# Output weights split during attention, and projection, norm and rounding of neighbouring token tiles interleaved

## What was changed

The output weights and the bias row are loaded and split late in attention (steps 906 to 986), on ScalarE (high part) and VectorE (low part), into the buffers of the even head pairs, which are free by then. The first attention slices are loaded before attention ends. The bias is added by two matmuls of each tile from a high and a low row. In the third stage the row sum, the normalisation, the scaling and the copy of the transposes move to ScalarE; VectorE's program interleaves tile t with tile t-1, TensorE transposes tile t-2 behind the projection of tile t, and the transposes have two PSUM buffers. Slices are asked for a pair of tiles ahead. The fourth stage keeps its program; some of its buffers lie at other addresses.

```diff
+            OW_AT = [906 + 10 * c for c in range(NCH + 1)]
 # SyncE, end of attention
-                    for b in range(27, NB):
+                    for b in range(27, 30):
                         store_block(b)
+                    sp.wait_ge(og_stored.sem, 32 * 30)
+                    for i in range(2):
+                        for pl in range(2):
+                            osl0_in.up(sp.dma_start(
+                                out=osl[pl][i][:].rearrange("p (c t) -> p c t", t=256),
+                                in_=d_o[pl][:, i * 256:(i + 1) * 256]
+                                .rearrange("(c p) t -> p c t", p=128)), 16)
+                    for b in range(30, NB):
+                        store_block(b)
 # ScalarE and VectorE, attention
+                    def out_weight_hi(c):
+                        act.wait_ge(ow_in[c % 2].sem, 16 * (c // 2 + 1))
+                        if c < NCH:
+                            owhi_ready.up(act.activation(owp[0][:, c * E:(c + 1) * E],
+                                                         ow32[c % 2][:], AF.Copy))
...
+                    def out_weight_lo(c):
+                        dve.wait_ge(owhi_ready.sem, c + 1)
+                        if c < NCH:
+                            owlo_ready.up(dve.tensor_tensor(
+                                owp[1][:, c * E:(c + 1) * E], ow32[c % 2][:],
+                                owp[0][:, c * E:(c + 1) * E], op=AL.subtract))
...
 # GpSimd, attention
+                    def load_ow(c):
+                        if c < 2:
+                            pool.wait_ge(av_mm.sem, 7 * NIT)
+                        else:
+                            pool.wait_ge(owlo_ready.sem, c - 1)
...
+                        for c in range(NCH + 1):
+                            if it == (902 if c < 2 else OW_AT[c - 2] + 1):
+                                load_ow(c)
 # TensorE, third stage
-                    pe.wait_ge(owp_ready.sem, 16)
+                    def project(t):
...
+                        for oh in range(2):
+                            pe.matmul(o_ps5[par][:, oh * 512:(oh + 1) * 512], selob[:],
+                                      ob[:, oh * 512:(oh + 1) * 512], start=True, stop=False)
...
+                    for t in range(NTT + 2):
+                        if t < NTT:
+                            project(t)
+                        if t >= 2:
+                            turn(t - 2)
 # ScalarE, third stage
+                    def moments(t):
...
+                        xsum_ready.up(act.activation(sjunk[:], xp_t[par][:], AF.Copy,
+                                                     accum_out=sS[par][:]))
+                        act.wait_ge(xsum_ready.sem, 2 * t + 1)
+                        xsum_ready.up(act.activation(sjunk[:], xp_t[par][:], AF.Square,
+                                                     accum_out=sQ[par][:]))
+                    def scale(t):
+                        act.wait_ge(q2_ready.sem, t + 1)
+                        h2_scaled.up(act.activation(h2[t % 2][:], h2[t % 2][:], AF.Copy,
+                                                    scale=sB[t % 2][:]))
+                    def normalise(t):
...
+                        h2_norm.up(act.activation(h2[par][:], xp_t[par][:], AF.Identity,
+                                                  scale=sR[par][:], bias=sN[par][:]))
+                    def turned(t):
+                        act.wait_ge(kq2_T.sem, t + 1)
+                        kq2T_out.up(act.activation(kq2T[:, t * E:(t + 1) * E], t_ps5[t % 2][:],
+                                                   AF.Copy))
+                    for t in range(NTT + 2):
+                        if t < NTT:
+                            moments(t)
+                        if 1 <= t <= NTT:
+                            scale(t - 1)
+                        if t < NTT:
+                            normalise(t)
+                        if t >= 2:
+                            turned(t - 2)
 # VectorE, third stage
+                    for t in range(NTT + 1):
+                        if t < NTT:
+                            residual(t)
+                        if t >= 1:
+                            modulate(t - 1)
+                        if t < NTT:
+                            variance(t)
+                        if t >= 1:
+                            quantise(t - 1)
+                        if t < NTT:
+                            shift(t)
```

More of the change, by code:

```diff
@@ L64, in build_program @@
     d_selh = nc.dram_tensor("selh", [128, 128], F32, kind="ExternalInput").ap()
+    d_selo = nc.dram_tensor("selo", [64, 128], F32, kind="ExternalInput").ap()
     d_y = nc.dram_tensor("y", [TQ, E], F32, kind="ExternalOutput").ap()
@@ L90, in build_program @@
         selh = sb("selh_sb", [128, 128])
+        selob = sb("selob", [64, 128], BF16)
         magicC = sb("magicC", [128, 1])
@@ L119, in build_program @@
             hselb = sb("hselb", [128, 2], BF16, st=p1)
+            selof = sb("selof", [64, 128], st=p1)
             wm = [sb(f"wm{i}", [128, E], st=p1) for i in range(4)]
@@ L233, in _ @@
                     consts_in.up(sp.dma_start(out=hself[:], in_=d_hsel[:]), 16)
+                    consts_in.up(sp.dma_start(out=selof[:], in_=d_selo[:]), 16)
                     load_xn(0)
@@ L577, in query @@
                                                       qo[0][k % 2][:], op=AL.subtract))
-                    dve.wait_ge(consts_in.sem, 64)
+                    dve.wait_ge(consts_in.sem, 80)
                     dve.tensor_copy(hselb[:], hself[:])
+                    dve.tensor_copy(selob[:], selof[:])
                     dve.tensor_copy(identb[:], identf[:])
@@ L655, in build_program, with at @@
         sbb_bc = sb("sbb_bc", [128, E])
-        owb_bc = sb("owb_bc", [128, E])
-        with contextlib.ExitStack() as p4:
[L660 to L665, removed]
+        ob = sb("ob", [64, E], BF16)
+        home = (nc.sbuf_base + 31) // 32 * 32
+        sb("home_fence", [128, 40960 + 32], mybir.dt.uint8)
+        def at(name, shape, dtype, offset):
+            return nc.alloc_sbuf_tensor_at(name, shape, dtype, offset=offset)
+        owp = [at(f"owp{p}", [128, NCH * E], BF16, home + 16384 * p) for p in range(2)]
+        ow32 = [at(f"ow32_{i}", [128, E], F32, home + 32768 + 4096 * i) for i in range(2)]
+        osl_home = nc.sbuf_usable_end // 32 * 32 - 16384
+        osl = [[at(f"osl{p}_{i}", [128, NCH * 256], BF16, osl_home + 8192 * p + 4096 * i)
+                for i in range(2)] for p in range(2)]
+        with contextlib.ExitStack() as p4:
+            kg = [[at(f"kg{p}_0", [128, S], BF16, home + 8192 * p),
+                   sb(f"kg{p}_1", [128, S], BF16, st=p4)] for p in range(2)]
+            qg = [[at(f"qg{p}_0", [128, TQ], BF16, home + 16384 + 4096 * p),
+                   sb(f"qg{p}_1", [128, TQ], BF16, st=p4)] for p in range(2)]
+            vg = [[at(f"vg{p}_0", [128, KC * 128], BF16, home + 24576 + 8192 * p),
+                   sb(f"vg{p}_1", [128, KC * 128], BF16, st=p4)] for p in range(2)]
             NP = 6
@@ L716, in build_program @@
             rows_in = Sig(nc, "rows_in")
+            ow_in = [Sig(nc, f"ow_in{i}") for i in range(2)]
+            owhi_ready = Sig(nc, "owhi_ready")
+            owlo_ready = Sig(nc, "owlo_ready")
+            osl0_in = Sig(nc, "osl0_in")
             def qpiece(g):
@@ L875, in _ @@
                             magnitudes(A_AT.index(it))
+                        if it in OW_AT:
+                            out_weight_hi(OW_AT.index(it))
                         if b >= 1 and kc == SUM_AT:
@@ L930, in mod_rows @@
                                                                1.0, op=AL.add))
+                    def out_weight_lo(c):
[4 more added lines that the diff above has]
+                                owp[0][:, c * E:(c + 1) * E], op=AL.subtract))
+                        else:
+                            owlo_ready.up(dve.tensor_tensor(ob[32:33, :], ow32[0][32:33, :],
+                                                            ob[32:33, :], op=AL.subtract))
                     def total(j):
@@ L979, in _ @@
                             low_out(b - 1)
+                        if it in OW_AT:
+                            out_weight_lo(OW_AT.index(it))
                         if it in M_AT:
@@ L1034, in store_ternary @@
                             out=QW[j][1][c, :, si * 1024:(si + 1) * 1024], in_=qwq[g % 2][:]), 16)
-                    rows_in.up(pool.dma_start(out=owb_bc[:], in_=d_owb.to_broadcast([128, E])), 16)
+                    def load_ow(c):
+                        if c < 2:
+                            pool.wait_ge(av_mm.sem, 7 * NIT)
+                        else:
+                            pool.wait_ge(owlo_ready.sem, c - 1)
+                        if c < NCH:
+                            ow_in[c % 2].up(pool.dma_start(
+                                out=ow32[c % 2][:], in_=d_owT[c * 128:(c + 1) * 128, :]), 16)
```

(169 more changed lines are left out.)

25 lines of the change are left out of this document (4 added, 21 removed).

## What the kernel has to compute

```python
h = _layernorm(x) * (1 + ca) + sa
x = x + ga * attention(h)           # 16 heads, 4096 keys, then o @ out_w.T + out_b
h = _layernorm(x) * (1 + cb) + sb
x = x + gb * ffn(h)                 # silu(gate) * up, then down; inner width 4096
# ffn: rows rounded to 127 / max|row| steps, weights rounded to -1, 0, 1
```

## The kernel as it stood

| what | us |
|---|---|
| time, median of 3 (lowest, highest) | 3587.09 (3571.12, 3596.82) |
| profiled execution, time and span of its slowest core | 3578.79 and 3576.9 |
| spans of the 8 cores | 3554.0 to 3576.9 |
| TensorE, VectorE, ScalarE busy over the span | 3113.6, 2454.8, 1594.4 |
| 2620 to 2860: bias add, times ga, plus x (L1190, L1193, L1197), each | 1.213, 1.226, 1.226 |
| row sum (L1200), normalisation (L1215) | 1.220, 0.812 |
| times cb, plus sb, row maximum (L1218, L1221, L1224), each | 1.225, 1.225, 1.220 |
| scaling, rounding, copy of the transposes (L1237, L1242, L1245) | 0.753, 0.812, 0.691 |
| a VectorE operation on one column | 0.15 to 0.16 |
| square of a tile on ScalarE (L1168) | 1.057 |
| eight transposes of the last tile on TensorE (L1155) | 1.01 |

### One profiled run, no edit

How to read it: one execution, slowest core, us unless ns; L and a number is a source line. 1 busy time by engine, 2 the same in 40 slices (tenths; PEclk the granted TensorE clock), 3 DMA queues, 4 the chain that set the end, 5 groups by cost and what they waited for, 6 DMA issues and landing times. The chain is left out here.

```text
span 3576.9 us, 63290 instructions; the slowest of 8 cores (3554.0 to 3576.9 us)
## 1 busy us (share of the span) xinstructions
PE 3113.6 (87%) x23076; PEld 1251.4 (35%) x23076; DVE 2454.8 (69%) x2718; ACT 1594.4 (45%) x1784; POOL 269.5 (8%) x483
## 2 busy tenths in 40 slices
PE   0589894988499999999999999999277699999998
PEld 0244441332133333333333333333033344444444
DVE  4656552777388888888888889888367744444444
ACT  2444311877376666566666566666100022222221
POOL 0112111221110000000000000000000000000000
PEclk7789997999699999999999999999699899999999
DMA  7555426778741313114141131110433220000000
GB/s 225 180 168 172 152 94 175 230 202 205 134 135 44 109 48 103 48 45 108 44 109 48 44 107 45 49 50 13 151 111 95 71 71 24 24 24 25 24 24 24
DMA packets 182058, 335.85 MB, mean 94 GB/s; under 512 B 78032, under 2 KB 108112, under 8 KB 179712
## 3 DMA queue, kind: packets, MB, share of 16 engines
q0 software_dynamic: 54544, 191.61, 17.6%
q1 hardware_dynamic: 124912, 131.81, 13.6%
q10 hardware_dynamic: 2304, 8.39, 0.6%
HBM read 252.05 MB, written 79.71 MB: 93 GB/s over the span
## 5 line engine op out<-in xcount | busy, mean ns | idle before, releaser
L973 DVE SCALAR_TENSOR_TENSOR plo<-p 128x1024 bf16<-128x1024 f32 x1024 | 1201.2, 1220 | 349.4 <-ACT p L872 344.9
L872 ACT ACTIVATE p<-s_ps,negCp 128x1024 f32<-128x1024 f32 x1024 | 1088.5, 1111 | 529.8 <-PE s_ps L792 529.2
L792 PE MATMUL s_ps<-qg,kg 64*128 64x512 bf16 x6144 | 768.0, 382 | 130.6 <-ACT p L872 82.1
L812 PE MATMUL o_ps<-p,vg 128*64 128x512 bf16 x4096 | 647.8, 395 | 0.0
L792 PEld LDWEIGHTS s_ps<-qg,kg 64*128 64x128 bf16 x6144 | 259.4, 95 | 625.2 <-issue 395.6
L812 PE MATMUL o_ps<-plo,vg 128*64 128x512 bf16 x2048 | 392.0, 379 | 14.4 <-DVE plo L973 13.2
L1315 PE MATMUL g_ps<-wg,kq2T 128*128 128x512 fp8e4 x1024 | 389.0, 380 | 1.3 <-PEq L1099 1.3
L1317 PE MATMUL u_ps<-wu,kq2T 128*128 128x512 fp8e4 x1024 | 388.9, 380 | 0.0
L341 PE MATMUL ring<-wvp,hp 128*128 128x512 bf16 x1536 | 343.1, 385 | 3.2 <-DVE v L561 3.2
L824 PE MATMUL sum_ps<-p,onesb 128*32 128x512 bf16 x2048 | 328.5, 398 | 0.0
L824 PE MATMUL sum_ps<-plo,onesb 128*32 128x512 bf16 x2048 | 313.6, 385 | 0.0
(11 more groups left out here) (166 smaller groups left out, 2440.4 us busy)
## 6 DMA issues: line engine op xcount, KB each, us to landing
xn<-xs SPq DMA_DIRECT2D x32, 512.0 KB, 8.3
xb<-xT SPq DMA_DIRECT2D x8, 2048.0 KB, 18.9
d_h<-hp POOLq DMA_DIRECT2D x16, 1024.0 KB, 5.4
d_v<-vo POOLq DMA_DIRECT2D x64, 256.0 KB, 2.4
kg<-d_h SPq DMA_DIRECT2D x16, 1024.0 KB, 11.0
abuf<-wgT POOLq DMA_DIRECT2D x32, 512.0 KB, 5.9
dbuf<-wmodT POOLq DMA_DIRECT2D x32, 512.0 KB, 6.1
vg<-d_v SPq DMA_DIRECT2D x16, 1024.0 KB, 23.3
```

What stands on the lines that cost most here:

```text
L792: mm = pe.matmul(s_ps[it % 2][:, hh * 512:(hh + 1) * 512], kg[lp][t2][base:base + 64, kc * 128:(kc + 1) * 128], qg[rp][t2][base:base + 64, ...
L812: pe.matmul(o_ps[b % 2][64 * hh:64 * hh + 64, :], vg[lp][t2][:, vcol:vcol + 64], rt[:, hh * 512:(hh + 1) * 512], start=(pi == 0 and kc == ...
L872: p_ready.up(act.activation(p32[it % NP][:], s_ps[it % 2][:], AF.Exp, bias=negCp[:, pair:pair + 1], scale=0.125))
L973: plo_ready.up(dve.scalar_tensor_tensor(plo[it % NP][:], p32[it % NP][:], CENTRE, phi[it % NP], op0=AL.mult, op1=AL.subtract))
```

## On the chip

New time over old: 0.9612, so faster.

The changed kernel takes 3452.07 us (median of 4, 3435.0 to 3735.27), the one before 3591.95 us (median of 4, 3571.12 to 3620.4; one execution more than in the table ahead of the prediction). The ratio is 0.9612, 95% interval 0.9563 to 0.9662: about 139 us saved. The forecast was 3467 us, 3450 to 3488.

What follows compares the result with a forecast made beforehand. Bounds: TensorE's wait for output weights, then VectorE's 16.37 us serial chain per tile. The next stage starts 125 us earlier (61 from the wait); less up to 7 us and some microseconds, net about 120: 3467 us, range 3450 to 3488.

Steps and rivals of the forecast that it cites:

- both large terms of the sum: Between attention and the fourth stage: 61 us from the wait before projection and the shorter time per tile, together 125 us.
- what was taken off from them: Up to 7 us for added operations late in attention, some microseconds in the first projection tiles; net gain about 120 us.
- the hole: TensorE's wait between attention and projection: the start moves from 2595.8 us to about 1 us after 2533.6, 61 us gained.
- The period: Third stage, time from one tile to the next: from VectorE's 16.37 us to TensorE's about 11.7, 16 tiles about 187 us.
- ScalarE and VectorE operations late in attention: Nine operations on each engine, costing up to 7 us where they delay an exponential.
- residual rows that share the DMA engines: First tiles of the third stage: rows loaded beside the gate and up weights, costing some microseconds.
- The low clock at the start: Start of the third stage: TensorE's low clock adds 2 us to the 16 tiles' about 187 us.
- the last tile's own chain: End of the third stage: about 21 us after the 16 tiles, so the next stage starts near 2744 us.
- The other side: TensorE's clock stays low through the third stage, some 23 us a tile, time near 3625 us; slower by over 1%: 0.02.

## Afterwards

### Why the prediction was right

The time lies in the range, but only 2 us above its lower end (3452 in 3450 to 3488 us), and the median of the three executions that count in the ratio, 3445 us, lies below it. The mechanism held, and both large terms of the sum came out near their size; what was taken off from them did not show, and attention, to which the change only added work, was 10.7 us shorter in the profiled execution. That part is luck and not forecast.

- **The main cause is two gains in the stretch between attention and the feed-forward part: 59.2 us from the hole before the projection and 69.2 us from the time of a tile.** They are 128.4 of the 137.5 us by which the eight cores' mean span fell. The forecast had 61 us for the hole and 125 us for both before its deductions, so some 64 us for the stage.
- **The hole.** The forecast was that projection starts about 1 us after the block boundary when the weights are ready. Its first matmul started after 0.03 us, with the bias row, and the first of the projected rows 0.95 us later. With the split alone put back into the third stage the kernel took 3504.34 us, the hole was 80.2 us again instead of 18.7, and the stage behind it kept its length (204.4 and 204.9 us).
- **The period.** The forecast was that VectorE's serial chain of 16.37 us a tile would fall below TensorE's work, about 11.7 us, and that TensorE would set the pace. Tiles are 11.45 us apart and TensorE has no gap; the 0.25 us less make 4 us over 16 tiles, most of the 5 us by which the stage came out shorter than forecast. Leaving out a third of TensorE's products cut the stage from 204.9 to 180.7 us, and then VectorE's chain, a wait of 0.75 us for ScalarE included, held it at 9.84 us a tile. The Trainium skill, "TensorE: Matmul & The Clock Gate", section "Wait — 56ns, not 53.3ns?", gives 215.7 ns between starts at full clock for 512 columns and 55.6 ns for 128; fifty and eight of them make 11.23 us as an estimate. The trace agrees within 2% (11.45 us).
- **Which half of the program change made the period.** The stage was 274.1 us with neither, 266.1 us with the operations moved to ScalarE but tiles taken one after the other, 220.0 us with tiles interleaved but the operations left on VectorE, and 204.9 us with both. Moved operations without interleaving save 8 us, since VectorE then waits 6.4 us of each tile for ScalarE; on top of the interleaving they save 15, since the other tile's work fills most of those waits (0.7 us a tile is left). All but the first of these four kernels also have the bias as two matmuls and a second buffer for the transposes, so the steps from 274.1 us contain these too; no run takes them out, and their share is not known.
- **The deductions did not show.** Up to 7 us were taken off for ScalarE and VectorE operations late in attention. Attention took 1892.3 to 1905.7 us with them in four kernels and 1898.5 and 1903.0 us without in two: no cost shows above a spread of 13 us, and 7 us could hide in it. Some microseconds were taken off for residual rows that share the DMA engines with 8 MB of weights. This term was nothing: VectorE waited for these rows on no core, and TensorE was busy in all of the first 57 us. With a third of TensorE's products left out the wait does come, up to 5.3 us on a core, so it was TensorE's pace that hid it. The low clock at the start (0.87 between 2543 and 2560 us) was sized rightly at 2 us: the first tile's 48 matmuls took 12.38 us, the second's 10.53. So was the last tile's own chain, 21.4 us where 21 were forecast.
- **What stays open.** The measured saving is about 139 us (121 to 157 by the interval), the two gains 128. The rest is about the size of attention's difference between the two profiled executions, 10.7 us, which lies inside the spread of four kernels with the same attention program; that it is chance is likely and not shown.
- **The other side.** The way to a slower kernel was that TensorE keeps its lower clock level. The granted clock was 1.00 from 2560 to 2720 us, with TensorE busy throughout; before, with gaps in each tile, it was 0.87 to 0.93 between 2596 and 2840 us. The forecast's 3625 us for this case does not follow from its own tile of 23 us, which gives about 3642 us (16 tiles of 23 us and 21 us from 2534.6 us on, against 2869.0 before); nothing hangs on it.

### What to carry to other kernels

When one engine takes each tile through a long chain, interleaving neighbouring tiles in its program can be worth more than moving operations away. Here moving them without interleaving turned most of the moved work into waits (a stage of 266.1 us, against 220.0 us with interleaving alone). Both together pay until the next engine is full, and that engine's work for a tile can be worked out from the trace before the change (here about 11.7 us on TensorE, and 11.45 measured). Preparation that stands in front of a stage, such as splitting weights, can go into an earlier stage that has idle time on those engines and buffers that have come free. Here nearly the whole wait was saved (61.5 us), a cost in the earlier stage did not show above a spread of 13 us, and the saving added to that of the stage.

### What the runs showed of the hardware

Interleaving shortened VectorE's program even where no engine was waited for. Four operations of the changed kernel, timeline of core 5:

```profile
2637.07 1.23 DVE L1298 TENSOR_TENSOR xp_t<-xp_t,xo_t 128x1024 f32<-128x1024 f32 x1 [0.17 <-DVE xp_t L1294]
2638.21 1.22 DVE L1304 TENSOR_TENSOR h<-h,cb_bc 128x1024 f32<-128x1024 f32 x1
2639.88 1.23 DVE L1307 TENSOR_TENSOR h<-h,sbb_bc 128x1024 f32<-128x1024 f32 x1 [0.46 <-DVE h L1304]
2641.21 1.22 DVE L1310 TENSOR_REDUCE sA<-h 128x1 f32<-128x1024 f32 x1
```

The second belongs to another tile and needs nothing of the first: it starts 1.14 us after it, 0.09 us before the first's recorded end. The fourth needs the third and starts 1.33 us after it. So an independent neighbour saved about 0.2 us. This may be one reason why VectorE's chain was shorter than expected, 9.84 us instead of 10.3 with the moved operations and 12.52 instead of 13.7 without; how much of these differences it makes was not measured. The Trainium skill, "VectorE: DVE Perf Modes", section "The DRAIN you can't avoid", says that the next operation starts only when the pipeline of the one before has emptied, and that one which is not held starts earlier. The trace shows such an earlier start, by the 0.09 us above; what the page counts as held was not varied in any run.

In the profiled execution of the changed kernel TensorE was busy in all of the 590 us between 2760 and 3350 us, in the fourth stage, on each of the eight cores at once, and on core 5 in all of the 160 us between 2560 and 2720 us, in the projection. The granted clock was 1.00 in both windows, on every core in the first.
